# Last stage of a graph and expert network: the shared network's second product as three fp32r passes

**Profile.** One profiled execution on the slowest core, in us unless ns is written; L12 is line 12 of the kernel. 1 busy time (PEld: TensorE's weight loads), 2 busy tenths in 40 slices (PEclk: granted clock), 3 DMA queues, 4 the chain that ended last, 5 costly groups with the idle time before them and its releaser, 6 DMA issues. The chain is left out here.

```text
span 1399.1 us, 27051 instructions
## 1 busy us (share of the span) xinstructions
PE 1234.2 (88%) x6352; PEld 892.8 (64%) x6352; DVE 1170.8 (84%) x4115; ACT 988.8 (71%) x1909; POOL 807.8 (58%) x754
## 2 busy tenths in 40 slices
PE   5998699746599999999999996189999999999998
PEld 4776366534477777777777775166666666666665
DVE  5886588899699999999999997488888888888885
ACT  1333365478499999999999996267777777777774
POOL 3342455550477777777777772766666666666630
PEclk9999555568799999999999999599999999999999
DMA  5665455430022233232222254122222222222210
GB/s 178 218 230 162 126 164 166 127 132 1 23 77 77 77 81 78 77 77 77 77 82 75 77 76 69 50 68 64 66 81 62 66 78 65 67 71 72 66 48 23
DMA packets 136908, 124.18 MB, mean 89 GB/s; under 512 B 14654, under 2 KB 116386, under 8 KB 135715
## 3 DMA queue, kind: packets, MB, share of 16 engines
q1 hardware_dynamic: 119459, 88.03, 20.4%
q0 software_dynamic: 17408, 35.69, 11.4%
HBM read 83.89 MB, written 39.77 MB: 88 GB/s over the span
## 5 line engine op out<-in xcount | busy, mean ns | idle before, releaser
L1046 POOL DMA_INDIRECT exg<-xln_scratch,eidx x288 | 322.8, 1121 | 127.7 <-issue 69.4
L1359 POOL DMA_INDIRECT yg<-expert_rows_scratch,idx x256 | 250.2, 977 | 96.5 <-issue 72.7
L1200 DVE TENSOR_TENSOR ehl<-ehr,ehh 128x512 fp32r<-128x512 f32 x288 | 197.6, 686 | 29.7 <-ACT ehh L1071 29.7
L1068 ACT ACTIVATE ehr<-p_eh,bc 128x512 f32<-128x512 f32 x288 | 198.5, 689 | 27.0 <-PE p_eh L1110 19.3
L1071 ACT ACTIVATE ehh<-ehr 128x512 fp32r<-128x512 f32 x288 | 182.2, 633 | 9.1
L1366 POOL TENSOR_TENSOR root_l<-pre_l,mhalf 128x4 f32<-128x4 f32 x64 | 67.0, 1048 | 112.0 <-DVE pre_l L1646 111.3
L1108 PE MATMUL p_eh<-exh,wh 128*128 128x512 f32 x288 | 126.2, 438 | 1.5 <-DVE exl L1195 1.5
L1108 PE MATMUL p_ey<-ehh,wh 128*128 128x512 f32 x288 | 126.1, 438 | 1.1 <-DVE ehl L1200 0.9
L1110 PE MATMUL p_eh<-exh,wl 128*128 128x512 f32 x288 | 114.1, 396 | 0.0
L1109 PE MATMUL p_eh<-exl,wh 128*128 128x512 f32 x288 | 113.6, 395 | 0.0
L1110 PE MATMUL p_ey<-ehh,wl 128*128 128x512 f32 x288 | 113.5, 394 | 0.0
(11 more groups left out here) (223 smaller groups left out, 3176.6 us busy)
## 6 DMA issues: line engine op xcount, KB each, us to landing
expert_rows_scratch<-eyo SPq DMA_DIRECT2D x72, 256.0 KB, 2.5
xtok<-in_x_tok SPq DMA_DIRECT2D x8, 1024.0 KB, 5.6
an<-in_a_t SPq DMA_DIRECT2D x16, 512.0 KB, 4.4
xln_scratch<-xl SPq DMA_DIRECT2D x16, 512.0 KB, 5.1
at<-in_a_t SPq DMA_DIRECT2D x32, 256.0 KB, 2.9
out<-outx SPq DMA_DIRECT2D x32, 256.0 KB, 2.4
wj<-in_w_grp SPq DMA_DIRECT2D x16, 321.0 KB, 3.1
exg<-xln_scratch,eidx POOLq DMA_INDIRECT x288
```

Of the source, the lines that this page charges most:

```text
L1046: pool.indirect_dma_start(out=xg[p][:, k, :], out_offset=None, in_=xln_d, in_offset=bass.IndirectOffsetOnAxis(ap=idx[p][:, k:k + 1], axis=0))\
L1068: nc.scalar.activation(hr[c % 2][:, :], p_h[c][:, :], ACT.Relu, bias=bc[p][:, c:c + 1])\
L1200: nc.vector.tensor_tensor(hl[:, c, :], hr[c % 2][:, :], hh[:, c, :].bitcast(F32), ALU.subtract)\
L1359: pool.indirect_dma_start(out=yg[p][:, c, k, :], out_offset=None, in_=y_d, in_offset=bass.IndirectOffsetOnAxis(ap=idx[p][:, c, k:k + 1], a ...
```

**Timings so far.**

| what | value |
|---|---|
| time, median of 3 runs | 1403.35 us (1402.08 to 1403.92) |
| the profiled execution: time, span | 1400.94 us, 1399.1 us |
| 1000 to 1200 us of the span: busy PE, VectorE, ScalarE, GpSimd | 190.06, 177.12, 149.26, 129.41 us |
| the same stretch: granted TensorE clock | 1.00 |
| 1340 to 1399 us: busy PE, VectorE | 54.19, 38.73 us |
| from one `gr` on ScalarE to the next (1156.11, 1171.34) | 15.2 us |
| product of `hs` with `ws`, two records each | 644 ns a record |
| passes of `up` (L1472, L1473, L1476) | 484, 397, 400 ns |
| ScalarE's copy into `x4h` (L1423), 128x512 | 0.63 us |

**Reference program.**

```python
def _shared_mlp(x, W1, b1, W2, b2, W3, b3):
    h = jax.nn.relu(x @ W1 + b1)
    h = jax.nn.relu(h @ W2 + b2)          # all inner sizes are 128
    return h @ W3 + b3

x = x + _L0_gnn_ref(_layernorm(x), adj, ...)        # five small graph convolutions
x = x + _L0_ffn_ref(_layernorm(x), ...)             # 8 experts, 2 of them for each row
x = x + _L1_gnn_ref(_layernorm(x), adj, ...)        # relu(D^-1/2 (A + I) D^-1/2 (x W^T + b))
x = x + _L1_ffn_ref(_layernorm... , ...)            # shared + gated
# _L1_ffn_ref: shared = _shared_mlp(x, sW1, sb1, sW2, sb2, sW3, sb3)
#              gated  = sum of the 2 best of 4 expert networks, weighted by a softmax of softmax gates
```

**Modification.** Weights `ws[:, P:2 * P]` are split once into `s2h` and `s2l`. In each turn ScalarE copies `hs[0]` to the fp32r tile `hsh` behind the relu that wrote it, and VectorE subtracts it into `hsl`, in most turns between the two blocks of `choice`. TensorE forms the product in three passes. The third waits for `hsl`.

```diff
--- before.py
+++ after.py
@@ -1312,6 +1312,12 @@
             x4t_ready = sem("l_x4t_ready")
             x4h_ready = sem("l_x4h_ready")
             x4l_ready = sem("l_x4l_ready")
+            s2h = alloc(ctx, "s2h", [P, P], F32R)
+            s2l = alloc(ctx, "s2l", [P, P], F32R)
+            hsh = alloc(ctx, "hsh", [P, W], F32R)
+            hsl = alloc(ctx, "hsl", [P, W], F32R)
+            hsh_ready = sem("l_hsh_ready")
+            hsl_ready = sem("l_hsl_ready")
             w1_s = sem("l_w1_s")
             hl_done = sem("l_hl_done")
             gr_ready = sem("l_gr_ready")
@@ -1455,6 +1461,8 @@
                             normalise(j - 2, 1, root[1])
                         if hidden:
                             relu(c, 4, hs[0][:, :], bs[:, 0:1])
+                            act.wait_ge(h_ready, 8 * c + 7)
+                            nc.scalar.activation(hsh[:, :], hs[0][:, :], ACT.Copy).then_inc(hsh_ready, 1)
 
                     turns5(act, NB, body)
 
@@ -1503,7 +1511,13 @@
                             last.then_inc(ag_done, 1)
                         if finish:
                             second(c - 1, 6, 1)
-                            product(c - 1, 7, [(p_h[1][:, :], ws[:, P:2 * P], hs[0][:, :])])
+                            pe.wait_ge(h_ready, 8 * c)
+                            pe.wait_ge(hsh_ready, c)
+                            nc.tensor.matmul(p_h[1][:, :], s2h[:, :], hsh[:, :], start=True, stop=False)
+                            nc.tensor.matmul(p_h[1][:, :], s2l[:, :], hsh[:, :], start=False, stop=False)
+                            pe.wait_ge(hsl_ready, c)
+                            nc.tensor.matmul(p_h[1][:, :], s2h[:, :], hsl[:, :], start=False, stop=True)\
+                              .then_inc(h_done, 1)
                         if hidden:
                             pe.wait_ge(x4t_ready, j - 2)
                             if finish:
@@ -1592,9 +1606,11 @@
                     nc.vector.scalar_tensor_tensor(wg1[:, :], wg1[:, :], 1.0 / D, wgcn[:, :], ALU.mult, ALU.add)\
                       .then_inc(set_, 1)
                     nc.vector.tensor_copy(w1h[:, 0:E1, :], w1[:, :, :])
+                    nc.vector.tensor_copy(s2h[:, :], ws[:, P:2 * P])
                     nc.vector.tensor_copy(w1h[:, E1, :], ws[:, 0:P]).then_inc(w1_s, 1)
                     dve.wait_ge(w1_s, 1)
                     nc.vector.tensor_tensor(w1l[:, 0:E1, :], w1[:, :, :], w1h[:, 0:E1, :].bitcast(F32), ALU.subtract)
+                    nc.vector.tensor_tensor(s2l[:, :], ws[:, P:2 * P], s2h[:, :].bitcast(F32), ALU.subtract)
                     nc.vector.tensor_tensor(w1l[:, E1, :], ws[:, 0:P], w1h[:, E1, :].bitcast(F32), ALU.subtract)\
                       .then_inc(set_, 1)
                     pri = cf[:, CF_PRI + E0 - E1:CF_PRI + E0].unsqueeze(1).to_broadcast([P, R, E1])
@@ -1785,11 +1801,22 @@
                             dve.wait_ge(cw_s, 2 * j - 4)
                             nc.vector.tensor_tensor(cws[:, 1, :, :], cw[:, :, :], cws[:, 0, :, :].bitcast(F32),
                                                     ALU.subtract).then_inc(cw_ready, 1)
+                        filling = isinstance(j, int) and j < 8
+
+                        def rest():
+                            dve.wait_ge(hsh_ready, j - 2)
+                            nc.vector.tensor_tensor(hsl[:, :], hs[0][:, :], hsh[:, :].bitcast(F32), ALU.subtract)\
+                              .then_inc(hsl_ready, 1)
+
+                        if hidden and (filling or not complete):
+                            rest()
                         if complete:
                             dve.wait_ge(gathered[p], 64 * i + 128)
                             dve.sem_inc(passed, 1)
                             for r in range(R):
                                 choice(0, r)
+                            if hidden and not filling:
+                                rest()
                             if not (isinstance(j, int) and j >= NB - 2):
                                 nc.vector.tensor_copy(idx[p][:, :, :], pos_i[:, :, bass.ds(R * (j + 2), R)])\
                                   .then_inc(idx_ready, 1)
```

**After the run.** Run time went up by 0.57%.

| what | before | after |
|---|---|---|
| time, median of 10 runs each | 1402.49 us | 1410.76 us (1407.12 to 1412.25) |
| the profiled execution: time, span | 1400.94 us, 1399.1 us | 1411.7 us, 1409.9 us |
| first to last `gr` on ScalarE (starts) | 895.10 to 1367.50: 472.4 us | 897.73 to 1378.13: 480.4 us |
| mean turn, 24 turns in the middle | 15.19 us | 15.48 us |

The ratio of after to before is 1.0057, with a 95% interval of 1.0045 to 1.0069: slower by 6 to 10 us, about half of the 17 us that were forecast. The loss lies in the last stage: its `gr`, which ScalarE writes once a turn, come 8.0 us further apart in sum, and the turns are 0.29 us longer.

What follows compares the result with a forecast made beforehand. The prediction took GpSimd's and VectorE's stretches to set the last stage's turn. About 0.57 us in 29 turns, 16.5 us, plus under 1 us for the last turns and set-up, made 1403.4 + 17 = 1420 us, range 1411 to 1426.

Steps and rivals of the forecast that it cites:

- ScalarE's copy: Last stage, before the copies of `x4t` and `agt`: about 0.63 us, fits into the 1.3 us wait before `gr`.
- not TensorE: Opposite case, last stage: TensorE, 95% busy, sets the turn, VectorE's addition hides, 0.2 us in 32 turns won, 1397 us; faster 0.06.
- GpSimd's stretch: Last stage, part of each 15.2 us turn: power, four gathers, power; GpSimd then idles 3.0 us a turn for `pre_l`.
- VectorE's stretch: Last stage, part of each turn: program order from `nb` over the two blocks of `xtok` sums to the next `pre_l`.
- What the passes save: TensorE's product, last stage: 0.96 us becomes 0.78 us; the 0.2 us was counted as nothing.
- the term of the subtraction: VectorE, between the two blocks of `xtok` sums: 0.67 us less 0.1, about 0.57 us in 29 turns, 16.5 us.
- the queue's own time: VectorE's 0.3 us a turn of waits before the `xtok` sums: mostly this, so only about a third can hide work.

**Why the time rose by 8 us and not by the 17 us forecast.**

The main cause of the loss is VectorE's added subtraction, and the size of the loss is set by where it stands. It stands between the two blocks of sums that add the experts' rows into `xtok`, and occupies 0.60 us of VectorE in each turn; about 0.3 us of that falls into idle time that VectorE had in every turn anyway. The kernel before took 1402 us; with ScalarE's copy alone it took 1400.23 us; with copy and subtraction, and the old product, 1409.83 us; with the whole change 1410.76 us.

- **VectorE and GpSimd set the turn, not TensorE.** The forecast said that the turn consists of GpSimd's stretch from one `root_l` on and of VectorE's stretch up to the next `pre_l`. That held. TensorE, busy for 190 of 200 us in this stage, is no limit: with the three passes alone (no copy, no subtraction, the third pass taking the high part again) the time fell by 2 us (ratio 0.9983, 0.9973 to 0.9993), which the last paragraph of this part finds elsewhere, and with everything but the passes the loss was as large as with them (1.0055 against 1.0057). What the passes save, 0.2 us a turn, turned into a longer wait of TensorE for VectorE's `x4l` (the low part of the fourth layer's rows), 6.5 us in 13 turns in place of 3.9. GpSimd's own wait didn't grow with the turn (37.0 us in 13 turns, 39.1 before), because one gather a turn, beside the subtraction, took 1.41 to 1.59 us in most turns in place of about 0.95.
- **ScalarE's copy is free.** It was to fit into the 1.3 us a turn in which ScalarE waits before `gr`. Alone it gave a ratio of 0.9989 (0.9980 to 0.9999).
- **The step that failed is the term of the subtraction: 0.67 us less 0.1 us hidden.** Both sizes were off, the second one most: 0.1 us for what measured 0.31. The 0.67 us was the length of a record, and records of neighbouring VectorE instructions overlap: such a subtraction started at 1159.38 us and the next instruction at 1159.98, 0.60 us. And the part that hides was put at about a third of the 0.3 us of waits that the profile listed before the `xtok` sums, as "most of these waits look like the queue's own time". Some of it is: the second block starts 0.22 us behind the start of the copy into `idx` in the turns ahead of the loop, and 0.34 or 0.45 us in the loop, where register instructions come between. What failed is the step from there to the small part that could hide, as the queue's own time was filled too. The listed idle time fell from 4.2 us to 1.3 us in 13 turns, 0.22 us a turn, and about 0.1 us more was in the record of the small copy into `idx`, which is 0.17 us long where the second block can start 0.08 us behind the copy's start. Together 0.3 us was hidden.
- **Why it could hide there.** The second block of sums reads the rows that the first has just written, and waits for a semaphore of it and then for the loop's register instructions. With the subtraction in between, the semaphore instruction comes 0.1 us behind the subtraction's start, so that all this passes while VectorE is at work. Before, the second block started 1.39 or 1.50 us behind the first one, in turn; with the subtraction in between it started 1.74 us behind. A second subtraction in the same place pushed it to 2.34 us and cost 17 us, and a subtraction of the same size in a place without a wait, behind the one into `x4l` (with the old product), cost 17 us in place of 8. With these sizes, which were read from the traces after the fact, the forecast's own sum gives 0.60 less 0.31, or 0.29 us in the 28 turns in which the subtraction stands there: 8.1 us, where 8.3 was measured.
- The page "VectorE: DVE Perf Modes" of the Trainium skill, section "The DRAIN you can't avoid", says that a semaphore behind each of eight copies cost nothing extra. It also says that a read of what the operation just before has written is not safe by itself, and that a semaphore is one of the things that make it so. The kernel waits on a semaphore there. The first statement doesn't carry over to these short dependent blocks: even ahead of the loop, without register instructions behind the wait, the second block started 0.22 us behind the small copy, and 0.08 us with 0.60 us of other work in front of the copy. Here the measurement decides.

What stays open is a small matter: with ScalarE's copy alone, and with the passes alone, the kernel was about 2 us faster than before. The traces show where: in both kernels the second block of sums started 1.39 or 1.40 us behind the first in each of the loop's 26 turns, where before it was 1.39 and 1.50 in turn, and 1.74 once. That is 1.6 us in sum, and the first and the last `gr` came 470.8 and 470.5 us apart in place of 472.4. So the gain lies in this gap, and not in a shorter product; why the longer gap of every second turn went away was not tested. Against the shorter gap the subtraction costs 0.35 us a turn (1.74 less 1.39), in 28 turns 9.8 us, and the kernels with and without it, both with the copy, are 9.6 us apart.

**What to carry to other kernels.**

Where an engine runs its program in order and stands idle between two of its own instructions, because one needs the other's result or because its own control instructions come between, an independent instruction put into that gap can cost only what sticks out of it: look at the gap in starts before pricing an addition. A wait that a listing puts down to "issue" may be such a gap too. Price an instruction by the distance from its start to the next one's, not by its record. And before work is taken off a busy engine, see whether it already waits in the turn for the engine that is to take the work over.

**What the runs showed of the hardware.**

A VectorE subtraction of 128x512 fp32 values with a record of 0.67 to 0.69 us occupied the engine for 0.59 to 0.61 us from its start to the next one's, in four places of four kernels. A GpSimd gather that ran beside such a subtraction between the blocks took 1.41 to 1.59 us in most turns, where in the kernel before the same gather took 0.95, and about 2.0 to 2.2 us in most turns with two subtractions there. A product of 128x512 in three fp32r passes occupied TensorE for 0.80 us from start to start, the single fp32 product 0.96 us, at a granted clock of 1.00 in both kernels from 1000 to 1200 us: with its rows to be split by two other engines, it gains only 0.16 us.
